# Decoder layer: the two rows that each token fetches from the routed experts are added to X by VectorE in two instructions, and GpSimd no longer adds them to each other

## The chip, the cores and the metric

The kernel runs on one core of a Trainium2 chip. The metric is the device time of one execution in microseconds (us), the median of several runs. The engines are named as in the profile: PE is TensorE (PEld its weight loads), DVE is VectorE, ACT is ScalarE, POOL is GpSimd, SP is SyncE. Each engine works through its own list of instructions in order, and engines wait for each other through semaphores.

## What is computed

The reference is two decoder layers over 64 sequences of 128 tokens of width 128. Each layer adds a gated cross attention to x, and then a gated feed-forward part:

```python
x = x + tanh(g_xattn[0]) * L0_xattn(layernorm(x), ctx, mask, ...)
x = x + tanh(g_ffn[0])   * L0_ffn(layernorm(x), ...)    # 8 experts, 2 per token
x = x + tanh(g_xattn[1]) * L1_xattn(layernorm(x), ctx, ...)
x = x + tanh(g_ffn[1])   * L1_ffn(layernorm(x), ...)
# in L0_ffn, the routed part:
y = einsum('te,eth->th', wdense, eo)     # two of the 8 weights are not zero
return y + shared
```

So the routed part of L0_ffn adds two weighted expert rows to every token. The change concerns this sum.

## The kernel before

The kernel is written engine by engine, with the order of each engine's instructions laid down by hand. It runs three blocks one after the other. The first is the cross attention of layer 0. The second is the mixture of experts; it leaves the weighted expert rows in a DRAM tensor `routed_out` and, in the SBUF tile `homes`, the two row numbers of every token. The third block, from 502 us of the profiled span on, does both parts of layer 1. Its first half ("the c part", to about 930 us) does cross attention and its feed-forward layer, its second half ("the d part") the last feed-forward part. `X`, a tile of 128 partitions (tokens) by 64 sequences by 128 values, stays in SBUF throughout.

The c part works on groups of four sequences: NG = 16 groups, tiles of 128 x 512. It is a software pipeline. In step k every engine's `group(k)` issues pieces of up to six groups: group k is fetched, group k-1 gets its first layer norm (norm 0), self attention, second layer norm (norm 1) and queries, group k-2 its scores and softmax, group k-3 its output projection, third norm (norm 2) and first feed-forward matmuls, group k-4 the fourth norm (norm 3), group k-5 the add to X. A norm has three parts on three engines: DVE computes the moments (`lean_moments`, L296 to L306, the last of which writes `c_ln_vareps`), POOL raises it to the power -1/2 and forms the shift (`lean_pool`, L313 and L315), ACT applies both (`lean_apply`, L322).

The steps that the change touches:

- `fetch(c, g, half)` on POOL (L2540 to L2549): four times per group, two indirect DMAs each, of a row per token from `routed_out` into `yr[:, g % 2, c]` (`c_yr` in the profile). `c` is 0 for the first and 1 for the second row of a token. `got[g % 2]` counts what has landed; the group's eight transfers raise it by 16 * 8.
- `sum_routed(g)` on POOL (L2551 to L2554): first thing in POOL's `group(g + 1)`, it waits for all eight transfers, adds the second rows to the first and raises `yr_ready`.
- `add_routed(g)` on DVE (L2660 to L2663): last thing in DVE's `group(g)`, it waits for `yr_ready`, adds the sum to X, and raises `xr_ready`.
- `moments0(g)` on DVE, in `group(g + 1)` behind `biggest` and `below_biggest` of an older group (L2736 and L2744, which read the scores from PE), computes the moments of norm 0 from X.
- In POOL's `group(k)` the order is: `sum_routed(k-1)`, two fetches, norm 0 of k-1, `last(k-5)` (L2576, L2578), two fetches, norm 2, two fetches, `residual2` (L2568), norm 1 of k-1, two fetches, norm 3, `residual1(k-1)` (L2561).

Of the kernel before, what the change touches and what calls it, by code (L numbers as in the profile page):

```python
# [16 lines left out]
GB = 4  # L17
# [5 lines left out]
def later(g, n):  # L23

    return not isinstance(g, int) or g >= n
# [16 lines left out]
def flamingo_gated(nc, x, ctx_tokens, mask, g_xattn, g_ffn, W, diagonal, gate_w, wg, wu, wd, swg, swu, swd,  # L42
# [13 lines left out]
    def sem(name):  # L56

        s = nc.alloc_semaphore(name=name)
        sems_of_phase.append(s)
        return s  # L60
# [7 lines left out]
    def sb(stack, name, shape, dt=F32):  # L68
        return stack.enter_context(nc.sbuf_tensor(name, shape, dt))
# [4 lines left out]
    with top:  # L74
# [16 lines left out]

        weights_b = ExitStack()
        E, _, INTER = wg.shape
        SH = swg.shape[1]
        ST = -(-SH // P)
# [212 lines left out]
        def lean_pool(pool, g, slot, tiles, sems):  # L308

            _, _, vareps, rstd_t, shift_t, negmean = (t[:, slot] for t in tiles)  # L310
            _, _, moments, rstd, shift, _ = sems
            pool.wait_ge(moments, g + 1)
            pool.tensor_tensor(rstd_t, vareps, half_neg[:, :], ALU.pow).then_inc(rstd, 1)  # L313
            pool.wait_ge(rstd, g + 1)
            pool.tensor_tensor(shift_t, negmean, rstd_t, ALU.mult).then_inc(shift, 1)  # L315
# [394 lines left out]
        with ExitStack() as st:  # L710
# [181 lines left out]
            def on(g):  # L892

                return 0 <= g < NG
# [898 lines left out]
        with ExitStack() as st:  # L1793
# [28 lines left out]
            yr = sb(st, "c_yr", [P, 2, 2, GB, D])  # L1822
# [70 lines left out]
            inv_ready = sem("c_inv_ready")  # L1893
            ivT_done = sem("c_invT_done")
            pads_zeroed = sem("c_pads_zeroed")
            yr_ready = sem("c_routed_summed")
            xr_ready = sem("c_routed_added")
            tp_done, tp_ready = sem("c_probsT_done"), sem("c_probsT_ready")
            pv_done, pvc_ready, ca_ready = sem("c_pv_done"), sem("c_pv_copied"), sem("c_ca_ready")
# [8 lines left out]
            got = [sem("c_routed_even"), sem("c_routed_odd")]  # L1908
# [74 lines left out]
            def bcast(t):  # L1983
                return t[:, :].unsqueeze(1).broadcast_to([P, GB, D])

            with nc.Block() as block:
# [549 lines left out]
                @block.gpsimd  # L2536
                def _(pool):

                    def fetch(c, g, half):

                        if g >= 2:
                            pool.wait_ge(yr_ready, g - 1)
                            pool.wait_ge(xr_ready, g - 1)
                        for b in (2 * half, 2 * half + 1):
                            pool.indirect_dma_start(  # L2545
                                out=yr[:, g % 2, c, b, :], out_offset=None, in_=ys,
                                in_offset=bass.IndirectOffsetOnAxis(
                                    ap=homes[:, c, g * GB + b:g * GB + b + 1], axis=0)).then_inc(got[g % 2], 16)

                    def sum_routed(g):  # L2550
                        s = g % 2  # L2551
                        pool.wait_ge(got[s], 16 * 2 * GB * (g // 2 + 1))
                        pool.tensor_tensor(yr[:, s, 0, :, :], yr[:, s, 0, :, :], yr[:, s, 1, :, :], ALU.add)\  # L2553
                            .then_inc(yr_ready, 1)  # L2554

                    def residual1(g):

                        pool.wait_ge(n1_ready, g + 1)
                        if g >= 2:
                            pool.wait_ge(y2_ready, g - 1)  # L2560
                        pool.tensor_tensor(r1[:, g % 2, :, :], n1[:, :, :], bcast(rows_bc[:, G1, :]), ALU.mult)\  # L2561
                            .then_inc(r1_ready, 1)

                    def residual2(g):
                        pool.wait_ge(n2_ready, g + 1)
                        if g >= 1:
                            pool.wait_ge(y3_ready, g)
                        pool.tensor_tensor(r2[:, :, :], n2[:, :, :], bcast(rows_bc[:, G2, :]), ALU.mult)\  # L2568
                            .then_inc(r2_ready, 1)

                    def last(g):

                        pool.wait_ge(n3_ready, g + 1)
                        if later(g, 1):
                            pool.wait_ge(x_ready, g)
                        pool.tensor_tensor(o3[:, :, :], n3[:, :, :], bcast(g3), ALU.mult).then_inc(o3_ready, 1)  # L2576
                        pool.wait_ge(o3_ready, g + 1)
                        pool.tensor_tensor(o3[:, :, :], o3[:, :, :], bcast(b3), ALU.add).then_inc(o3b_ready, 1)  # L2578

                    def norm(i, g):  # L2580
                        lean_pool(pool, g, g % 2, lns[i], sems[i])

                    def group(k):
                        if k == 0:
                            constants()
                        if k == NG + 2:
                            pool.wait_ge(xr_ready, NG)
                            d_norm(0, 0)
                        if on(k - 1):
                            sum_routed(k - 1)  # L2590
                        if on(k):
                            fetch(0, k, 0)
                        if on(k - 1):
                            norm(0, k - 1)
                        if on(k - 5):
                            last(k - 5)
                        if k == 4:
                            pads()
                        if on(k):
                            fetch(1, k, 0)  # L2600
                        if on(k - 3):
                            norm(2, k - 3)
                        if k == NG + 2:
                            d_norm(1, 1)
                        if on(k):
                            fetch(0, k, 1)
                        if on(k - 3):
                            residual2(k - 3)
                        if on(k - 1):
                            norm(1, k - 1)  # L2610
                        if on(k):
                            fetch(1, k, 1)
                        if on(k - 4):
                            norm(3, k - 4)
                        if on(k - 1):
                            residual1(k - 1)

                    def constants():
                        pool.memset(pr[:, :, HM:HM + 1], 0.0).then_inc(pads_zeroed, 1)
                        pool.memset(ones[:, :], 1.0)  # L2620
                        pool.memset(ones_bf[:, :], 1.0)
                        pool.memset(big[:, :], BIG).then_inc(ones_ready, 1)

                    def pads():
                        pool.memset(xh[:, :, :, :].bitcast(F32), 0.0)
                        pool.memset(xl[:, :, :, :].bitcast(F32), 0.0).then_inc(d_padded, 1)

                    def d_norm(g, slot):
                        _, _, vareps, rstd_t, _, negmean = (t[:, slot] for t in dln)
                        _, _, d_var, d_rstd, _, _ = lnD  # L2630
                        pool.wait_ge(d_var, g + 1)
                        pool.tensor_tensor(rstd_t, vareps, half_neg[:, :], ALU.pow).then_inc(d_rstd, 1)  # L2632
                        pool.wait_ge(d_rstd, g + 1)
                        if g >= 1:
                            pool.wait_ge(za_ready, g)
                        for b in range(GB):
                            i = pool.tensor_scalar(dxn[:, b, :], X[:, g * GB + b, :], negmean[:, b:b + 1],
                                                   rstd_t[:, b:b + 1], ALU.add, ALU.mult)
                        i.then_inc(dnormed, 1)

                    def d_group(g, slot, nxt, nxt2):
                        if nxt2 is not None:
                            d_norm(nxt2, slot)
                        if later(g, 1) is False:
                            last(NG - 1)


                    for k in range(NG + 4):
                        group(k)
                    over_groups(pool, d_group, lambda: None)  # L2650

                @block.vector
                def _(v):
# [4 lines left out]
                        lean_moments(v, g, g % 2, src, lns[i], sems[i])  # L2658

                    def add_routed(g):  # L2660
                        v.wait_ge(yr_ready, g + 1)
                        xg = X[:, g * GB:(g + 1) * GB, :]
                        v.tensor_tensor(xg, xg, yr[:, g % 2, 0, :, :], ALU.add).then_inc(xr_ready, 1)  # L2663

                    def moments0(g):
                        v.wait_ge(xr_ready, g + 1)
# [189 lines left out]
                    def group(k):  # L2856
# [58 lines left out]
                        if on(k):  # L2915
                            add_routed(k)
# [137 lines left out]
```

## Time and profile before

| | us |
|---|---|
| three runs | 1153.14, 1156.54, 1156.83 |
| median | 1156.54 |
| the profiled execution, its own time | 1158.96 |
| its span (first to last instruction) | 1157.3 |

| engine | busy in the span, us | share |
|---|---|---|
| PE | 989.0 | 85% |
| DVE | 937.8 | 81% |
| ACT | 766.5 | 66% |
| POOL | 620.9 | 54% |

The shares are means over three blocks that differ. From 641 to 881 us the c part repeats one pattern with a period of about 23.9 us, so there one period is read in place of the average. A row of the timeline gives start, duration, engine, line, operation, output<-input, shapes and count; a bracket at its end tells how long the engine had been idle just before and what released it.

### The profile page before, as it was taken

Reading aid. Unit: us, or ns where it says so; the run is one execution under the profiler, and the core shown is the slowest. Engines: PE = TensorE matmul, PEld = TensorE weight load, DVE = VectorE, ACT = ScalarE, POOL = GpSimd, SP = SyncE. Lnnn points to the kernel's source line nnn. Section 1 sums busy time; section 2 is a strip of 40 time slices with the busy share of each in tenths; the row PEclk is TensorE's granted clock in tenths of the full one; section 3 lists DMA queues with packets and bytes.
Section 4 is the critical chain, followed back from the end, with each engine's and each line's share of the span. In section 5 each row is a group of like instructions: output and inputs, shape, how many; then the busy total and the mean of one; then the engine's idle time right before and its main releaser. Section 6 shows DMA issues by size and latency. Waiting matters only on the chain.

```text
span 1157.3 us, 22607 instructions
## 1 busy us (share of the span) xinstructions
PE 989.0 (85%) x6235; PEld 745.0 (64%) x6273; DVE 937.8 (81%) x3093; ACT 766.5 (66%) x1638; POOL 620.9 (54%) x718
## 2 busy tenths in 40 slices
PE   4886698888749999962799999999999988999997
PEld 3665576767537888851466666666666666777775
DVE  4996699888747888866889988998989867888885
ACT  3664687766537777732477777777777756777775
POOL 2220478787724444446578888888886353323220
PEclk9998799999969999985699999999999999999998
DMA  3546432323368888832122211222121000010000
GB/s 105 134 130 143 125 92 83 91 82 92 115 188 269 271 281 279 277 107 46 27 38 39 39 35 32 39 38 38 35 35 26 1 1 10 19 29 19 20 28 28
DMA packets 129716, 100.91 MB, mean 87 GB/s; under 512 B 64600, under 2 KB 107392, under 8 KB 129616
## 3 DMA queue, kind: packets, MB, share of 16 engines
q1 hardware_dynamic: 115664, 57.31, 18.9%
q0 software_dynamic: 13952, 42.42, 12.4%
q8 instruction: 44, 0.72, 0.3%
q14 instruction: 56, 0.46, 0.1%
HBM read 43.57 MB, written 30.56 MB: 64 GB/s over the span
## 4 chain that ended last, share of the span: by engine, by line
PE 23%; DVE 13%; POOL 8%; issue 7%; ACT 3%; DMA 1%; DVEq 0%; POOLq 0%; ACTq 0%
PE c_psS L2272 3%; PE c_psS L2273 3%; PE c_psS L2274 3%; POOL c_yr L2545 3%; PE c_bA L2175 3%; POOL c_ln_rstd L313 3%; DVE c_ln_stats L296 2%; PE c_psO L2119 2%; DVE c_mx L2736 2%; PE c_psS L2093 2%; POOL c_yr L2553 1%; ACT c_n L322 1%; DVE c_sc L2744 1%; PE c_bB L2144 1%; DVE d_hm L2957 1%
## 5 line engine op out<-in xcount | busy, mean ns | idle before, releaser
L2545 POOL DMA_INDIRECT c_yr<-routed_out,homes x128 | 134.7, 1052 | 40.8 <-issue 38.4
L1418 POOL DMA_INDIRECT routed_rows<-b_xnw,b_slots x128 | 125.0, 977 | 47.5 <-issue 36.1
L322 ACT ACTIVATE c_n<-c_y,c_ln_shift,c_ln_rstd 128x128 f32<-128x128 f32 x192 | 79.1, 488 | 35.8 <-POOL c_ln_shift L315 35.7
L1445 POOL TENSOR_TENSOR b_hl<-b_hf,b_hh 128x512 fp32r<-128x512 f32 x40 | 51.6, 1290 | 87.9 <-ACT b_hh L1350 87.9
L313 POOL TENSOR_TENSOR c_ln_rstd<-c_ln_vareps,half_neg 128x4 f32<-128x4 f32 x64 | 67.6, 1056 | 46.1 <-DVE c_ln_vareps L306 45.5
L2272 PE MATMUL c_psS<-d_wkh,d_xl 128*128 128x512 f32 x192 | 88.6, 461 | 0.7
L2632 POOL TENSOR_TENSOR lnD_rstd<-lnD_vareps,half_neg 128x4 f32<-128x4 f32 x16 | 16.2, 1014 | 121.6 <-DVE lnD_vareps L306 121.6
L2491 ACT ACTIVATE c_kbd<-c_kbd,d_big,d_hsc 128x512 f32<-128x512 f32 x64 | 52.0, 813 | 38.8 <-DVE d_hsc L2963 38.8
L2273 PE MATMUL c_psS<-d_wkl,d_xh 128*128 128x512 f32 x192 | 76.4, 398 | 0.0
L2274 PE MATMUL c_psS<-d_wkh,d_xh 128*128 128x512 f32 x192 | 76.2, 397 | 0.0
L2175 PE MATMUL c_bA<-c_l2T,c_hT 128*128 128x128 f32 x512 | 62.2, 275 | 4.2 <-issue 2.4
L2175 PEld LDWEIGHTS c_bA<-c_l2T,c_hT 128*128 128x128 f32 x512 | 61.1, 192 | 0.4
L2093 PE MATMUL c_psS<-c_kbd,c_qT 64*128 64x308 f32 x256 | 53.3, 494 | 7.9 <-DVE c_sc L2744 7.1
L2353 ACT ACTIVATE c_pT<-c_psP 103x384 f32<-103x384 f32 x128 | 55.1, 485 | 6.6 <-PE c_psP L2106 6.2
L2119 PE MATMUL c_psO<-c_pT,c_vp 103*64 103x128 f32 (+1 forms) x768 | 57.5, 286 | 0.2 <-ACT c_pT L2353 0.2
L2119 PEld LDWEIGHTS c_psO<-c_pT,c_vp 103*64 103x64 f32 (+1 forms) x768 | 41.7, 139 | 24.6 <-issue 21.0
L2106 PEld LDWEIGHTS c_psP<-ident,c_pr 128*103 128x103 f32 x384 | 47.6, 173 | 15.4 <-issue 9.1
L2106 PE MATMUL c_psP<-ident,c_pr 128*103 128x128 f32 x384 | 55.2, 281 | 0.0
L2736 DVE TENSOR_REDUCE c_mx<-c_psS 128x8 f32<-128x616 f32 x64 | 50.8, 793 | 4.4 <-PE c_psS L2093 4.4
L2753 DVE TENSOR_REDUCE c_sm<-c_pr 128x8 f32<-128x616 f32 x64 | 50.3, 786 | 4.9 <-ACT c_pr L2345 3.9
L2957 DVE TENSOR_REDUCE d_hm<-c_kbd 128x1 f32<-128x512 f32 x64 | 43.7, 683 | 12.9 <-ACT c_kbd L2484 12.1
L2744 DVE TENSOR_TENSOR c_sc<-c_psS,c_mx 128x616 f32<-128x616 f32 x64 | 50.9, 795 | 1.1
(395 smaller groups left out, 3264.6 us busy)
## 6 DMA issues: line engine op xcount, KB each, us to landing
b_wc<-b_we POOLq DMA_DIRECT2D x40, 624.0 KB, 4.0
b_xnw<-routed_rows SPq DMA_DIRECT2D x40, 258.0 KB, 4.0
routed_out<-b_yw SPq DMA_DIRECT2D x40, 256.0 KB, 2.6
X<-in_x SPq DMA_DIRECT2D x16, 256.0 KB, 3.1
out_x<-X SPq DMA_DIRECT2D x16, 256.0 KB, 2.3
ctxs<-in_ctx SPq DMA_DIRECT2D x16, 154.0 KB
mski<-in_mask_BxS_if SPq DMA_DIRECT2D x16, 154.0 KB, 4.3
ctxv<-in_ctx SPq DMA_DIRECT2D x16, 154.0 KB
```

What stands on the lines that cost most here:

```text
L313: pool.tensor_tensor(rstd_t, vareps, half_neg[:, :], ALU.pow).then_inc(rstd, 1)
L322: i = act.activation(dst(b), src(b), ACT.Identity, bias=shift_t[:, slot, b:b + 1], scale=rstd_t[:, slot, b:b + 1])
L1418: pool.indirect_dma_start(out=xs, out_offset=bass.IndirectOffsetOnAxis(ap=slots[:, c, g * GB + b:g * GB + b + 1], axis=0), in_=xnw[:, g % ...
L2093: i = pe.matmul(psS[:, k, 0:HB], qT[half, slot, b * P:(b + 1) * P], kbd[half, slot, b, k * HB:(k + 1) * HB], start=True, stop=True)
L2106: i = pe.transpose(psP[0:CH, k, c * P:(c + 1) * P], pr[:, b % 2, at_key:at_key + CH], ident[:, :])
L2119: i = pe.matmul(psO[k * DB:(k + 1) * DB, b * P:(b + 1) * P], vp[0:chunk[c], slot, b, k, c, :], pT[0:chunk[c], b % 2, k, c, :], start=(c == ...
L2175: i = pe.matmul(at(bA, b), hT[:, f, b * P:(b + 1) * P], l2T[:, f, :], start=False, stop=(b == GB - 1 and f == FT - 1))
L2272: pe.matmul(psH[b % 2][:, :], lo, wkh[:, k, :], start=False, stop=False)
L2273: pe.matmul(psH[b % 2][:, :], h, wkl[:, k, :], start=False, stop=False)
L2274: i = pe.matmul(psH[b % 2][:, :], h, wkh[:, k, :], start=False, stop=(k == TAPS - 1))
L2545: pool.indirect_dma_start(out=yr[:, g % 2, c, b, :], out_offset=None, in_=ys, in_offset=bass.IndirectOffsetOnAxis(ap=homes[:, c, g * GB + ...
L2736: v.tensor_reduce(mx[:, b % 2, :].rearrange("p (k h) -> p k h", k=2), s4, AX.X, ALU.max)\
```

## The change

`sum_routed` and its semaphore go. `add_routed` now waits for the transfers themselves (`got`), adds the first rows to X, waits for that instruction by a new semaphore `xr_first`, and adds the second rows to X; only this second add raises `xr_ready`. A fetch into a buffer used two groups earlier waits for `xr_ready` alone.

```diff
-            yr_ready = sem("c_routed_summed")
+            xr_first = sem("c_first_routed_added")
...
                     def fetch(c, g, half):
                         if g >= 2:
-                            pool.wait_ge(yr_ready, g - 1)
                             pool.wait_ge(xr_ready, g - 1)
...
-                    def sum_routed(g):
-                        s = g % 2
-                        pool.wait_ge(got[s], 16 * 2 * GB * (g // 2 + 1))
-                        pool.tensor_tensor(yr[:, s, 0, :, :], yr[:, s, 0, :, :], yr[:, s, 1, :, :], ALU.add)\
-                            .then_inc(yr_ready, 1)
...
-                        if on(k - 1):
-                            sum_routed(k - 1)
...
                     def add_routed(g):
-                        v.wait_ge(yr_ready, g + 1)
+                        v.wait_ge(got[g % 2], 16 * 2 * GB * (g // 2 + 1))
                         xg = X[:, g * GB:(g + 1) * GB, :]
-                        v.tensor_tensor(xg, xg, yr[:, g % 2, 0, :, :], ALU.add).then_inc(xr_ready, 1)
+                        v.tensor_tensor(xg, xg, yr[:, g % 2, 0, :, :], ALU.add).then_inc(xr_first, 1)
+                        v.wait_ge(xr_first, g + 1)
+                        v.tensor_tensor(xg, xg, yr[:, g % 2, 1, :, :], ALU.add).then_inc(xr_ready, 1)
```

On POOL, in a step in the middle of the c part, this is the stretch from the last two fetches of a group to norm 0 of the same group. Before:

```order
L2545 DMA c_yr<-routed_out,homes 128x128 x2
L313 TENSOR_TENSOR c_ln_rstd<-c_ln_vareps,half_neg 128x4
L315 TENSOR_TENSOR c_ln_shift<-c_ln_negmean,c_ln_rstd 128x4
L2561 TENSOR_TENSOR c_r<-c_n,c_rows 128x512
L2553 TENSOR_TENSOR c_yr<-c_yr 128x512
L2545 DMA c_yr<-routed_out,homes 128x128 x2
L313 TENSOR_TENSOR c_ln_rstd<-c_ln_vareps,half_neg 128x4
```

The same stretch of POOL after the change (the file is seven lines shorter, so L2561 is now L2554, and L2545 is L2544):

```order
L2544 DMA c_yr<-routed_out,homes 128x128 x2
L313 TENSOR_TENSOR c_ln_rstd<-c_ln_vareps,half_neg 128x4
L315 TENSOR_TENSOR c_ln_shift<-c_ln_negmean,c_ln_rstd 128x4
L2554 TENSOR_TENSOR c_r<-c_n,c_rows 128x512
L2544 DMA c_yr<-routed_out,homes 128x128 x2
L313 TENSOR_TENSOR c_ln_rstd<-c_ln_vareps,half_neg 128x4
```

The add of 128x512 between `residual1` and the next two fetches is gone, and those fetches follow `residual1` at once.

On DVE this is the end of one step and the start of the next, from the last row sums of the softmax (`c_sm`) to the moments of norm 0. Before:

```order
L2753 TENSOR_REDUCE c_sm<-c_pr 128x8
L2759 RECIPROCAL c_iv<-c_sm 128x8
L2763 COPY c_iv<-c_iv 128x128
L2663 TENSOR_TENSOR X<-X,c_yr 128x512
L2736 TENSOR_REDUCE c_mx<-c_psS 128x8
L2744 TENSOR_TENSOR c_sc<-c_psS,c_mx 128x616
L296 BN_STATS c_ln_stats<-X 128x6 x4
```

And after the change:

```order
L2746 TENSOR_REDUCE c_sm<-c_pr 128x8
L2752 RECIPROCAL c_iv<-c_sm 128x8
L2756 COPY c_iv<-c_iv 128x128
L2654 TENSOR_TENSOR X<-X,c_yr 128x512
L2656 TENSOR_TENSOR X<-X,c_yr 128x512
L2729 TENSOR_REDUCE c_mx<-c_psS 128x8
L2737 TENSOR_TENSOR c_sc<-c_psS,c_mx 128x616
L296 BN_STATS c_ln_stats<-X 128x6 x4
```

One instruction has come in, of the same form as the one before it. Nothing else changes its place on these two engines, and nothing on PE, ACT and SP.

## Rows read from the trace of the kernel before

**Rows 1.** Tile view of c_yr: duration in ns min/median/max, starts; wait; landing.

```profile
L2553 POOL TENSOR_TENSOR c_yr<-c_yr x16: 1260/1270/1277, 525.6 to 880.3; 128x512 f32<-128x512 f32 x16
...
  DVE X L2663: 20.9, 13
...
DMA to landing us min/median/max: 2.5/2.7/4.2
```

**Rows 2.** Timeline of DVE, one period around 786 us.

```profile
784.64 0.23 DVE L2763 COPY c_iv<-c_iv 128x128 f32<-128x128 f32 x1
786.03 0.69 DVE L2663 TENSOR_TENSOR X<-X,c_yr 128x512 f32<-128x512 f32 x1 [1.16 <-POOL c_yr L2553]
786.64 0.79 DVE L2736 TENSOR_REDUCE c_mx<-c_psS 128x8 f32<-128x616 f32 x1
...
789.57 0.16 DVE L306 TENSOR_SCALAR c_ln_vareps<-c_ln_mv 128x4 f32<-128x4 f32 x1
...
799.94 1.69 DVE L305 TENSOR_SCALAR c_ln_negmean<-c_ln_mv 128x4 f32<-128x4 f32 x1
801.54 0.16 DVE L306 TENSOR_SCALAR c_ln_vareps<-c_ln_mv 128x4 f32<-128x4 f32 x1
```

**Rows 3.** Timeline of POOL in the same period.

```profile
781.10 0.95 POOL L2545 DMA_INDIRECT c_yr<-routed_out,homes  x1 [0.30 <-issue]
...
783.49 1.26 POOL L2561 TENSOR_TENSOR c_r<-c_n,c_rows 128x512 f32<-128x512 f32 x1
784.72 1.27 POOL L2553 TENSOR_TENSOR c_yr<-c_yr 128x512 f32<-128x512 f32 x1
786.16 1.47 POOL L2545 DMA_INDIRECT c_yr<-routed_out,homes  x1 [0.17 <-POOL c_yr L2553]
...
789.81 1.04 POOL L313 TENSOR_TENSOR c_ln_rstd<-c_ln_vareps,half_neg 128x4 f32<-128x4 f32 x1 [0.92 <-DVE c_ln_vareps L306]
...
800.31 1.28 POOL L2568 TENSOR_TENSOR c_r<-c_n,c_rows 128x512 f32<-128x512 f32 x1
801.78 1.05 POOL L313 TENSOR_TENSOR c_ln_rstd<-c_ln_vareps,half_neg 128x4 f32<-128x4 f32 x1 [0.19 <-DVE c_ln_vareps L306]
```

**Rows 4.** Timeline of PE in the same period: the scores that L2736 reads.

```profile
785.18 0.79 PE L2093 MATMUL c_psS<-c_kbd,c_qT 64*128 64x308 f32 x4
```

**Rows 5.** Timeline of all engines, group 0, 525 to 535 us.

```profile
525.59 1.26 POOL L2553 TENSOR_TENSOR c_yr<-c_yr 128x512 f32<-128x512 f32 x1 [1.62 <-DMA c_yr<-routed_out,homes]
526.88 0.69 DVE L2663 TENSOR_TENSOR X<-X,c_yr 128x512 f32<-128x512 f32 x1 [4.04 <-POOL c_yr L2553]
...
529.00 0.17 DVE L306 TENSOR_SCALAR c_ln_vareps<-c_ln_mv 128x4 f32<-128x4 f32 x1
...
529.68 1.05 POOL L313 TENSOR_TENSOR c_ln_rstd<-c_ln_vareps,half_neg 128x4 f32<-128x4 f32 x1
...
534.24 0.16 DVE L2811 TENSOR_SCALAR d_mean<-c_psS 128x2 f32<-128x2 f32 x1 [0.31 <-PE c_psS L2184]
```

**Rows 6.** Timeline of DVE, groups 1, 3 and 4.

```profile
546.52 0.69 DVE L2663 TENSOR_TENSOR X<-X,c_yr 128x512 f32<-128x512 f32 x1 [3.81 <-POOL c_yr L2553]
...
594.56 0.55 DVE L2763 COPY c_iv<-c_iv 128x128 f32<-128x128 f32 x1
...
617.38 1.28 DVE L2763 COPY c_iv<-c_iv 128x128 f32<-128x128 f32 x1
```

**Rows 7.** Timeline of all engines, 530.5 to 532.5 us: adds of DVE beside a fetch.

```profile
530.58 0.42 DVE L2704 TENSOR_TENSOR c_o<-c_n,d_cb 128x256 f32<-128x256 f32 x1
...
531.22 1.02 POOL L2545 DMA_INDIRECT c_yr<-routed_out,homes  x1 [0.16 <-issue]
...
531.63 0.43 DVE L2709 TENSOR_TENSOR c_o<-c_o,d_cb 128x256 f32<-128x256 f32 x1
```

**Rows 8.** Timeline of DVE, the add of the last group.

```profile
881.62 0.69 DVE L2663 TENSOR_TENSOR X<-X,c_yr 128x512 f32<-128x512 f32 x1 [1.33 <-POOL c_yr L2553]
```

**Rows 9.** Timeline of PE behind it.

```profile
883.91 0.79 PE L2093 MATMUL c_psS<-c_kbd,c_qT 64*128 64x308 f32 x4 [0.47 <-DVE c_sc L2744]
```

## The prediction, made before the changed kernel was run

> **What bounds the kernel now.** I first read the share of each engine: PE is busy 85% of the span, DVE 81%, and POOL only 54%. From these means one would say that POOL has time to spare and that DVE should get no more work. The chain of work that ended last says otherwise for the c part: from 641 to 881 us it runs in each period through POOL's norms, fetches and `sum_routed` into DVE's `add_routed`. So I read one period on the timelines of DVE, POOL and PE.
>
> On DVE the last copy of the softmax part ends at 784.87 us; then DVE stands idle for 1.16 us until POOL's sum is there, adds it to X, and goes on with `biggest` [rows 2]. On POOL, `residual1` ends at 784.75 us and `sum_routed` starts the moment before, at 784.72, without any wait; it takes 1.27 us [rows 3]. So it is the sum itself that DVE waits for, and not the transfers: they had landed by 784.72, or POOL would have waited. After the add the loop closes in three steps. The moments of norm 0 are ready at 789.73, 3.0 us after the end of the add [rows 2]. POOL has waited 0.92 us for them; from 789.81 it then works without a pause until `residual2` ends at 801.59, which is 11.78 us [rows 3]. DVE gets to the negated mean of norm 1 at 799.94, but this small instruction takes 1.69 us there and ends with `residual2`; its variance then starts POOL's norm 1 at 801.78 [rows 2, 3]. From there DVE works without a wait to the next add, and POOL to its next sum; the two come there within 0.1 us of each other, as they did in the rows above.
>
> The idle time of DVE before the add is 20.9 us in 13 of the 16 groups [rows 1]. Groups 0 and 1 have 4.04 and 3.81 of it, in the filling of the pipeline [rows 5, 6]; the other eleven groups (5 to 15) share 13.05 us, 1.19 us each. Groups 2 to 4 show no wait, because there the copy ahead of the add is itself held up while POOL sums: 0.55 and 1.28 us in groups 3 and 4 [rows 6] instead of 0.23 [rows 2].
>
> **What the change takes away.** POOL loses one instruction of 1.27 us per group [rows 1]. That alone would be worth nothing to POOL, which waits for norm 0 anyway; it then waits longer. What counts is that DVE no longer waits for it.
>
> **What it adds.** DVE gets a second add of the same shape, 0.69 us, and a wait of DVE for its own first add. The nearest row for that wait is in group 0: the add ends at 527.57 and the moments that depend on it, whose last instruction is at 529.00 [rows 5], follow within 0.04 us. I take 0.03 us. The new wait for the transfers costs nothing as long as they land before DVE comes. The last fetch of the group is issued at 781.10; with the median landing of 2.7 us it is there at 783.8, with the longest, 4.2, at 785.3 [rows 1, 3]; the bound of 784.72 from above is tighter. DVE's next instruction can start at 784.78 (instructions that don't wait overlap the one ahead by some 0.09 us; `biggest` starts at 786.64 behind an add that ends at 786.72 [rows 2]). Queued behind this wait is all of DVE's next step, so a late landing would be paid in full.
>
> **The sum of one group.** Both adds: 784.78 + 0.69 + 0.03 + 0.69 = 786.19, against 786.72 before: 0.53 us sooner. Then `biggest` may start at 786.11. Its scores are done on PE at 785.97 [rows 4], and PE's place there hangs on norm 1 and not on the add, so the gain could be at most 0.67 and 0.53 fits below it. From there the loop is as before: 3.0 us on DVE, 11.78 on POOL, and then DVE's work up to the next add. POOL gets to the fetch ahead of norm 0 1.3 us sooner, but norm 0 holds it until DVE's moments come; so POOL as well moves by 0.53 and not by 1.27.
>
> What may take something back is the time around the second add. POOL now issues its fetch while DVE adds, where before it stood behind an add. A fetch that starts beside an add takes 1.47 us where one alone takes 0.95 [rows 3]. It has about 4 us until norm 0, and hides. The other way round, the second add could wait for the fetch. One add of DVE in the trace starts inside a fetch, at 531.63 inside the one from 531.22 to 532.24; it takes 0.43 us, and the same form without a fetch beside it takes 0.42 [rows 7]. So the bounds are 0 and a whole fetch, 0.95 to 1.47, and I take 0 to 0.05, by the row of the same operation: 0.50 us a group, 5.5 us in eleven.
>
> The Trainium skill, page "SBUF — State Buffer", section "SBUF: two separate sides", says that VectorE and GpSimd share a pair of ports, held exclusively for the whole of an instruction, and that a VectorE instruction with two SBUF inputs contends for it with a GpSimd instruction that reads SBUF. Both adds are such instructions. By that rule the sum on POOL and the copies on DVE shut each other out, and in groups 3 and 4 the trace agrees (0.55 and 1.28 us against 0.23). What it would make of the second add is the rival of the held add below.
>
> **The ends of the c part.** In group 0 DVE waits for POOL, and POOL for the transfers until 525.59. Adds from there end at 527.00 instead of 527.57, and the moments at 528.60 instead of 529.17 [rows 5]. POOL's norm 0 started only at 529.68, since the sum and two fetches stood ahead of it; now it can start at 528.67, 1.0 us sooner. DVE's next dependent instruction, the mean at 534.24, had waited 0.31 us for PE; DVE itself gets there 0.57 sooner, so the gain is 0.57 + 0.31 = 0.88 at most. I take 0.9. In group 1 the wait is hidden, as the scores come later than the add. In groups 2 and 3 the second add costs more than the freed copy returns, some 0.1 us each, and in group 4 it returns 0.35 (1.05 us freed, 0.72 added): together +0.1. The last group gains as the others (its wait is 1.33 us [rows 8]), limited by PE's wait of 0.47 [rows 9]. The d part doesn't touch the change and moves as a whole.
>
> Sum: 5.5 + 0.9 + 0.1 = 6.5 us. Made against the profiled execution that is 1158.96 - 6.5 = 1152.5. That execution is 2.4 us above the median, and I take the same gain from the median: 1156.54 - 6.5 = **1150.0 us**. A difference under 0.3%, 3.5 us, is about what can't be told from no change here: the three runs differ by that much.
>
> **Rivals.**
>
> *As above*: chance 0.62, 1148 to 1153 us.
>
> *The wait only changes its name* (0.21). DVE waits for the transfers instead of the sum. If they land 0.5 us after 784.78, which the longest landing of 4.2 would do, a group gains nothing, and only group 0's 0.9 us is left: 1155.6. Against it speaks that in eleven groups POOL's sum, with the same wait, was not held up at a time at which DVE will ask; for it, that POOL and DVE come to this point within 0.1 us of each other, so that little has to shift. A second add that is held for part of a fetch gives the same.
>
> *The second add is held behind the fetch* (0.12), slower. POOL's fetch starts 0.17 to 0.30 us behind the instruction ahead of it [rows 3], so at about 785.0, inside the first add. If it takes what the two share when the first add ends, and is as long as the 1.47 us of the one beside an add, the second add starts with its end at 786.5 and ends at 787.2, 0.5 us later than the add now (786.72). In 13 groups (3 to 15) that is 6.1 us, less 0.9 at the start: 1161.7. It decides from a hold of 0.5 us on. For it speaks the fetch of 1.47 us, which shows that adds and fetches do disturb each other; against it the add of 0.43 us inside a fetch [rows 7]. By the rule of the page named above this is what one would expect if a fetch counts as an instruction that reads SBUF; the add at 531.63 does not bear that out.
>
> *The held negated mean comes free as well* (0.05). If POOL's order shifts against DVE so that the negated mean of norm 1 gets in ahead of `residual2`, DVE gains up to 1.5 us there. But POOL's norm 1 stays behind `residual2` (at best 0.19 sooner), and `biggest` then waits for the scores; 0.3 us a group more is all that is left: 1146.5.
>
> **How the numbers follow.** 1150.0 is the likeliest. Up to 1157 takes in the unchanged case; beyond it lies the slower rival and a little more, below 1147 the last one: 1147 to 1157. Faster by over 0.3%: 0.62 + 0.05 = 0.67; the same 0.21; slower 0.12.
>
> **What would show it.** In a period of the changed trace the first add starts without an idle time ahead of it, the second within 0.05 us behind the first, both at 0.69; the period is 0.5 us shorter than the 23.9 us of before; POOL's wait for norm 0 is about 1.7 us instead of 0.92; the negated mean of norm 1 is still held. An idle time ahead of the first add that ends with a transfer shows the wait that only changes its name, a second add over 0.8 us or a gap between the two the held add. If the gain per group is there but the time is not, something in the d part, which I took as moved and unchanged, would be wrong.

## The result and the profile after

The changed kernel takes 1142.78 us in the median (1140.02 to 1144.24), the kernel before 1155.86. The ratio is 0.9889, with a 95% interval of 0.9869 to 0.991. The change makes the kernel about 13 us faster, with an interval of 10 to 15 us. The forecast was 6.5 us, and the time lies below the range of 1147 to 1157.

The chain of work that ended last, as shares of the span by engine (part 4 of the page), first of the kernel before and then of the changed one:

```profile
PE 23%; DVE 13%; POOL 8%; issue 7%; ACT 3%; DMA 1%; DVEq 0%; POOLq 0%; ACTq 0%
```
```profile
PE 30%; DVE 13%; issue 5%; ACT 4%; POOL 3%; DMA 0%; ACTq 0%; DVEq 0%; POOLq 0%
```

POOL's share falls from 8% to 3% and PE's rises to 30%. This does not mean that POOL has left the loop: a kernel below (second wait in all fetches) has the same 30% and 3%, and still pays in full for a later start on POOL. The tile view of `c_yr` in the changed kernel, which answers to [rows 1] (L2654 is the first add, L2656 the second; the last line is DVE's idle time ahead of the first add, with the number of groups that have it):

```profile
L2544 POOL DMA_INDIRECT c_yr<-routed_out,homes x128: 941/984/2677, 509.4 to 862.5; - x128
...
L2654 DVE TENSOR_TENSOR X<-X,c_yr x16: 681/684/693, 522.6 to 866.8; 128x512 f32<-128x512 f32 x16
L2656 DVE TENSOR_TENSOR X<-X,c_yr x16: 691/692/694, 523.4 to 867.5; 128x512 f32<-128x512 f32 x16
...
  DVE X L2654: 5.4, 2
```

Of the 20.9 us of idle time in 13 groups [rows 1], 5.4 us in groups 0 and 1 are left. Both adds take 0.69 us. One period on DVE, which answers to [rows 2]:

```profile
774.49 0.23 DVE L2756 COPY c_iv<-c_iv 128x128 f32<-128x128 f32 x1
774.63 0.69 DVE L2654 TENSOR_TENSOR X<-X,c_yr 128x512 f32<-128x512 f32 x1
775.35 0.69 DVE L2656 TENSOR_TENSOR X<-X,c_yr 128x512 f32<-128x512 f32 x1
775.96 0.79 DVE L2729 TENSOR_REDUCE c_mx<-c_psS 128x8 f32<-128x616 f32 x1
...
778.89 0.16 DVE L306 TENSOR_SCALAR c_ln_vareps<-c_ln_mv 128x4 f32<-128x4 f32 x1
...
789.38 1.24 DVE L305 TENSOR_SCALAR c_ln_negmean<-c_ln_mv 128x4 f32<-128x4 f32 x1
790.53 0.15 DVE L306 TENSOR_SCALAR c_ln_vareps<-c_ln_mv 128x4 f32<-128x4 f32 x1
...
797.62 0.68 DVE L2654 TENSOR_TENSOR X<-X,c_yr 128x512 f32<-128x512 f32 x1
```

The first add follows the copy without a gap, the second the first within 0.03 us, and `biggest` the second at once. The next group's add is 22.99 us later, where the period was 23.85. The same period on POOL, which answers to [rows 3]:

```profile
773.32 1.27 POOL L2554 TENSOR_TENSOR c_r<-c_n,c_rows 128x512 f32<-128x512 f32 x1
774.75 1.48 POOL L2544 DMA_INDIRECT c_yr<-routed_out,homes  x1 [0.16 <-issue]
...
779.13 1.05 POOL L313 TENSOR_TENSOR c_ln_rstd<-c_ln_vareps,half_neg 128x4 f32<-128x4 f32 x1 [1.65 <-DVE c_ln_vareps L306]
...
786.65 0.20 POOL L315 TENSOR_TENSOR c_ln_shift<-c_ln_negmean,c_ln_rstd 128x4 f32<-128x4 f32 x1
787.00 1.01 POOL L2544 DMA_INDIRECT c_yr<-routed_out,homes  x1 [0.16 <-issue]
...
789.28 1.30 POOL L2561 TENSOR_TENSOR c_r<-c_n,c_rows 128x512 f32<-128x512 f32 x1
790.76 1.05 POOL L313 TENSOR_TENSOR c_ln_rstd<-c_ln_vareps,half_neg 128x4 f32<-128x4 f32 x1 [0.18 <-DVE c_ln_vareps L306]
```

POOL waits 1.65 us for norm 0, as forecast (1.7). But from the start of norm 0 (779.13) to the end of `residual2` (790.58) it needs 11.45 us, where it was 11.78 [rows 3]. These 0.33 us were not in the forecast. They are found in one place, the start of the fetch behind norm 2. In the kernel before it looked like this (timeline of POOL):

```profile
797.31 0.19 POOL L315 TENSOR_TENSOR c_ln_shift<-c_ln_negmean,c_ln_rstd 128x4 f32<-128x4 f32 x1
798.02 1.01 POOL L2545 DMA_INDIRECT c_yr<-routed_out,homes  x1 [0.51 <-issue]
```

POOL stood idle for 0.51 us ahead of this fetch, and stands idle for 0.16 us now (787.00). The change takes one of two semaphore waits away from the fetch.

Where the time went, by the starts of the same instructions in the two traces (us):

| stretch | before | after | gained |
|---|---|---|---|
| first fetch to the mean in group 0 (before at 534.24, after at 530.30) | 21.84 | 20.90 | 0.94 |
| from there to the add of group 2 (573.17, 568.13) | 38.93 | 37.83 | 1.10 |
| to the add of group 4 (618.62, 613.51) | 45.45 | 45.38 | 0.07 |
| to the add of group 15 (881.62, 866.75) | 263.00 | 253.24 | 9.76 |
| to the first moments of the d part (924.68, 910.53) | 43.06 | 43.78 | -0.72 |

That is 11.15 us. The spans differ by 15.4 us (1157.3 and 1141.9); the rest lies in stretches whose instructions are the same: the first fetch starts at 509.4 instead of 512.4, and the d part takes 231.4 instead of 232.6 us. Over all the traces of this document the first fetch starts anywhere from 507.4 to 513.6, and the d part takes 230.5 to 232.6, so I count only the 11 us as the change's own; 11.15 of 1156 is a ratio of 0.990, inside the interval.

How the gain splits at group 2 is not stable. In a second trace of the changed kernel the second and third rows of the table are 38.74 and 44.34 us, with gains of 0.19 and 1.11 in place of 1.10 and 0.07; their sum holds (83.21 and 83.08 us, against 84.38 before).

### The profile page after: what moved, and what is told of

It reads as the page before. It is cut to its first block, busy times and chain, and to the rows that moved or that the text cites. A ratio compares the mean times of both kernels' runs of the same rounds, so it can differ in the third digit from the quotient of the medians.

```text
span 1141.9 us, 22589 instructions
## 1 busy us (share of the span) xinstructions
PE 993.5 (87%) x6273; PEld 745.7 (65%) x6273; DVE 940.1 (82%) x3109; ACT 765.9 (67%) x1638; POOL 603.4 (53%) x702
## 4 chain that ended last, share of the span: by engine, by line
PE 30%; DVE 13%; issue 5%; ACT 4%; POOL 3%; DMA 0%; ACTq 0%; DVEq 0%; POOLq 0%
PE c_psO L2119 4%; PE c_psS L2273 3%; PE c_psS L2274 3%; PE c_psS L2272 3%; PE c_bA L2175 2%; PE c_psS L2093 2%; DVE c_ln_stats L296 2%; ACT c_n L322 2%; POOL c_ln_rstd L313 2%; PE c_bB L2082 1%; PE c_bC L2165 1%; PE c_bB L2144 1%; PE c_psP L2106 1%; DVE c_mx L2729 1%; PE c_psS L2269 1%
## 5 line engine op out<-in xcount | busy, mean ns | idle before, releaser
L2544 POOL DMA_INDIRECT c_yr<-routed_out,homes x128 | 133.6, 1043 | 30.7 <-issue 30.7
```

What stands on the lines that cost most here:

```text
L2544: pool.indirect_dma_start(out=yr[:, g % 2, c, b, :], out_offset=None, in_=ys, in_offset=bass.IndirectOffsetOnAxis(ap=homes[:, c, g * GB + ...
```

## Experiments

The theory after the result: a period gains 0.53 us because DVE no longer waits (as forecast), and 0.33 us because the fetch between norm 2 and `residual2` lost its second wait, which the loop runs through. The rival: the further gain comes from POOL being freer, in some way that has nothing to do with the wait. A second question is whether the freed POOL is worth nothing by itself, as I had written, and a third what the second add costs.

Periods are half the distance from the first add of group 12 to that of group 14 in each trace. Each ratio is to the kernel before, run beside the kernel of its row; as these pairs ran on several chips, ratios are to be compared rather than medians.

| run | period, us | median, us | ratio to before | 95% interval |
|---|---|---|---|---|
| before | 23.85 | 1156 | 1 | |
| the changed kernel | 22.99 | 1142.78 | 0.9889 | 0.9869 to 0.9910 |
| changed, second wait in all fetches | 23.32 | 1148.56 | 0.9925 | 0.9906 to 0.9944 |
| changed, second wait behind norm 2 only | 23.35 | 1149.47 | 0.9934 | 0.9916 to 0.9951 |
| changed, second wait in the other fetches | 22.98 | 1144.28 | 0.9887 | 0.9865 to 0.9909 |
| before, one wait in the fetches | 23.51 | 1150.56 | 0.9950 | 0.9933 to 0.9966 |
| changed, idle add on POOL | 24.05 | 1157.68 | 1.0006 | 0.9991 to 1.0022 |
| changed, idle fills on POOL | 22.98 | 1145.74 | 0.9909 | 0.9890 to 0.9927 |
| changed, one add only | 22.89 | 1142.99 | 0.9888 | 0.9870 to 0.9906 |
| changed, norm 1 ahead of residual2 | 22.59 | 1137.77 | 0.9854 | 0.9832 to 0.9876 |
| changed, residual2 behind the fetches | 22.58 | 1139.37 | 0.9867 | 0.9845 to 0.9888 |
| the changed kernel again | 22.98 | 1145.24 | 0.9911 | 0.9897 to 0.9926 |
| norm 1 ahead of residual2 again | 22.60 | 1140.51 | 0.9870 | 0.9853 to 0.9888 |

**The second wait given back to all fetches.**

```diff
                         if g >= 2:
+                            pool.wait_ge(xr_first, g - 1)
                             pool.wait_ge(xr_ready, g - 1)
```

> The changed kernel with a second wait given back to every fetch (on the semaphore of the first add, which is always met earlier than the other). Theory: the fetch with two waits starts 0.51 us behind the norm ahead of it and the one with a single wait 0.16 us, and this 0.35 us ahead of residual2 is part of the loop. Then the period goes from 22.99 us back by 0.33 to about 23.3, and the time rises by about 4 to 4.5 us over the changed kernel (ratio to before about 0.993). Rival: the part of the gain that I had not forecast comes from the freed POOL in some other way (less contention, earlier fetches); then the period stays at 22.99 and the ratio at 0.989.

The period is 23.32, 0.53 us below before and 0.33 above the changed kernel. So with two waits in the fetch, as it was, the change is worth in each group what the forecast had for the adds, and the difference is the wait.

**The second wait only in the fetch behind norm 2, and only in the other three.** Shown is the first of the two; the second has `!=` in place of `==`.

```diff
+                            if (c, half) == (0, 1):
+                                pool.wait_ge(xr_first, g - 1)
                             pool.wait_ge(xr_ready, g - 1)
```

> The second wait only in the one fetch call that stands between norm 2 and residual2 on POOL. Theory: all of the 0.33 us a period comes from this place, so the period is about 23.3 us and the ratio to before about 0.993, as with the wait in all four. Rival: what counts is the number of waits on POOL in total; then a quarter of the effect of the wait in all four, under 0.1 us a period.

> The second wait in the other three fetch calls of a step, not in the one between norm 2 and residual2. Theory: these wait beside a long instruction of POOL or have slack behind them (norm 0 waits 1.65 us for DVE; the transfers land before DVE asks), so the period stays at 22.99 to 23.05 us and the ratio at 0.989. Rival (number of waits): three quarters of the effect of the wait in all four, about 0.25 us a period, ratio about 0.992.

The timeline of POOL with the wait behind norm 2 only; the first fetch is the one behind norm 1, the second the one behind norm 2:

```profile
773.71 1.03 POOL L2546 DMA_INDIRECT c_yr<-routed_out,homes  x1 [0.16 <-issue]
...
791.11 0.20 POOL L315 TENSOR_TENSOR c_ln_shift<-c_ln_negmean,c_ln_rstd 128x4 f32<-128x4 f32 x1
791.82 1.01 POOL L2546 DMA_INDIRECT c_yr<-routed_out,homes  x1 [0.51 <-issue]
```

And with the wait in the other three; here the first fetch is the one behind norm 2, the second the one behind norm 1:

```profile
787.09 1.01 POOL L2546 DMA_INDIRECT c_yr<-routed_out,homes  x1 [0.16 <-issue]
...
792.69 1.03 POOL L2546 DMA_INDIRECT c_yr<-routed_out,homes  x1 [0.51 <-issue]
```

The same 0.35 us costs the whole 0.35 us of a period behind norm 2 (23.35) and nothing behind norm 1 (22.98). In the remaining two places a fetch stands behind an instruction of 1.27 us, and there it starts 0.16 us later with one wait and with two. So it is the place that counts, not the number of waits.

**The kernel before with one wait.**

```diff
                         if g >= 2:
-                            pool.wait_ge(yr_ready, g - 1)
                             pool.wait_ge(xr_ready, g - 1)
```

> The kernel before, with POOL's sum and one add on DVE, but the fetch waits for one semaphore instead of two (the one left implies the other). Theory: the loop of before runs through the same stretch of POOL, so the period falls from 23.86 by 0.33 to about 23.5 us and the time by 4 to 4.5 us, ratio about 0.996; the two parts add up to the whole change. Rival: the wait costs something only when POOL's sum is gone; then the period stays at 23.86 and the ratio at 1.000.

The timeline of POOL behind norm 2 in this kernel:

```profile
791.35 0.20 POOL L315 TENSOR_TENSOR c_ln_shift<-c_ln_negmean,c_ln_rstd 128x4 f32<-128x4 f32 x1
791.70 1.01 POOL L2544 DMA_INDIRECT c_yr<-routed_out,homes  x1 [0.16 <-issue]
```

The period falls by 0.34 us with POOL's sum in its old place. The two parts of the change add up: 0.34 and 0.53, and the whole is 0.86.

**An idle add on POOL at the place of the old sum.** It adds constants into a new tile that nobody reads.

```diff
                         if k == NG + 2:
                             pool.wait_ge(xr_ready, NG)
                             d_norm(0, 0)
+                        if on(k - 1):
+                            pool.tensor_tensor(idle_sum[:, :, :], bcast(rows_bc[:, G1, :]), bcast(rows_bc[:, G2, :]),
+                                               ALU.add)
```

> The changed kernel with an add of 128x512 put back on POOL at the place of the old sum, on constant rows into a tile that nobody reads; DVE still adds both rows and waits only for the transfers. Theory: POOL's freed 1.27 us is worth nothing by itself, only DVE's wait counts, so the period stays at 22.99 us (POOL's wait for norm 0 falls from 1.65 to about 0.3) and the ratio at 0.989. Rival (the Trainium skill, page SBUF — State Buffer, section SBUF: two separate sides: a VectorE instruction with two SBUF inputs and a GpSimd instruction that reads SBUF exclude each other): DVE's first add starts beside this instruction and is held to its end, some 1.2 us a period; the period goes to about 24.2 us and the time to 1156 to 1160 us, ratio 1.00 or above.

The theory for this run falls, and its rival is right. The timelines of DVE and of POOL in this kernel:

```profile
787.36 0.23 DVE L2760 COPY c_iv<-c_iv 128x128 f32<-128x128 f32 x1
787.50 1.77 DVE L2658 TENSOR_TENSOR X<-X,c_yr 128x512 f32<-128x512 f32 x1
789.30 0.69 DVE L2660 TENSOR_TENSOR X<-X,c_yr 128x512 f32<-128x512 f32 x1
```
```profile
786.18 1.27 POOL L2555 TENSOR_TENSOR c_r<-c_n,c_rows 128x512 f32<-128x512 f32 x1
787.41 1.30 POOL L2584 TENSOR_TENSOR c_idle_sum<-c_rows 128x512 bf16<-128x512 f32 x1
...
793.08 1.05 POOL L313 TENSOR_TENSOR c_ln_rstd<-c_ln_vareps,half_neg 128x4 f32<-128x4 f32 x1 [1.65 <-DVE c_ln_vareps L306]
```

Nobody waits for the idle add, and yet DVE's first add takes 1.77 us instead of 0.69: it is held while POOL adds, and ends at 789.27, 0.56 us behind the end of POOL's add (788.71). POOL itself has not become the bound, as it still waits 1.65 us for norm 0. The 1.08 us go straight into the period (24.05 against 22.99), and with the second add on top the kernel is no faster than the one before. So it is not enough that DVE doesn't wait for an add of POOL in this place: the add has to be gone.

**Idle fills on POOL in the same place,** to tell whether POOL's time or its reading does it.

```diff
+                        if on(k - 1):
+                            pool.memset(idle_sum[:, :, :], 0.0).then_inc(idle_half, 1)
+                            pool.wait_ge(idle_half, k)
+                            pool.memset(idle_sum[:, :, :], 0.0)
```

> As the run with the idle add on POOL, but POOL is kept busy at the same place by two fills of 128x512 (0.53 us each in the trace of before) that read no SBUF. Theory: the idle add held DVE's first add because it reads SBUF, not because POOL's time was taken; then the first add takes 0.69 us here, the period stays at 22.99 us and the ratio at 0.989. Rival: any instruction of POOL at this place holds DVE's add or puts off POOL's own chain; then the first add is held to the end of the fills, the period goes to 23.8 to 24.1 us and the ratio to 0.998 or above.

The timelines of DVE and of POOL:

```profile
775.94 0.65 DVE L2762 COPY c_iv<-c_iv 128x128 f32<-128x128 f32 x1
776.08 0.69 DVE L2660 TENSOR_TENSOR X<-X,c_yr 128x512 f32<-128x512 f32 x1
```
```profile
775.99 0.52 POOL L2585 MEMSET c_idle_sum<- 128x512 bf16 x1
776.56 0.52 POOL L2587 MEMSET c_idle_sum<- 128x512 bf16 x1
...
780.59 1.04 POOL L313 TENSOR_TENSOR c_ln_rstd<-c_ln_vareps,half_neg 128x4 f32<-128x4 f32 x1 [0.92 <-DVE c_ln_vareps L306]
```

The first add takes 0.69 us beside two fills, the period is 22.98, and norm 0 still finds POOL waiting. The copy ahead of the add is shown with 0.65 us instead of 0.23, but the add starts 0.14 us behind the copy's start, as in the changed kernel. POOL's time is free in this place; an add of POOL that reads SBUF is not.

The Trainium skill, page "SBUF — State Buffer", section "SBUF: two separate sides", says just this: a VectorE instruction with two SBUF inputs is locked out by a GpSimd instruction only if that one reads SBUF. In these two runs the trace agrees, with 1.77 against 0.69 us.

**One add only.** The second rows are left out of the sum in this kernel.

```diff
-                        v.tensor_tensor(xg, xg, yr[:, g % 2, 0, :, :], ALU.add).then_inc(xr_first, 1)
-                        v.wait_ge(xr_first, g + 1)
-                        v.tensor_tensor(xg, xg, yr[:, g % 2, 1, :, :], ALU.add).then_inc(xr_ready, 1)
+                        v.tensor_tensor(xg, xg, yr[:, g % 2, 0, :, :], ALU.add).then_inc(xr_ready, 1)
```

> The changed kernel without the second add; the second rows are fetched but left out of the sum. Theory: the second add costs its 0.72 us only as far as PE's scores are there sooner; they are done at 775.82 in a period in which the next reduction starts at 775.96, so the period falls by 0.1 to 0.15 us only, and the time by 1 to 2 us (ratio about 0.988). Rival: the add is in the loop with its whole length; then 0.7 us a period and 9 to 10 us (ratio about 0.981).

The timeline of DVE:

```profile
770.16 0.68 DVE L2653 TENSOR_TENSOR X<-X,c_yr 128x512 f32<-128x512 f32 x1
771.39 0.80 DVE L2726 TENSOR_REDUCE c_mx<-c_psS 128x8 f32<-128x616 f32 x1 [0.55 <-PE c_psS L2092]
```

The period is 0.10 us shorter, and the time is not to be told from that of the changed kernel. Without the second add DVE waits 0.55 us for PE's scores. So of the 0.72 us that the second add takes, 0.6 lie in time in which DVE would wait for PE.

**`residual2` moved on POOL.** One instruction of the loop is still held: the negated mean of norm 1 takes 1.24 us beside `residual2`. Two orders let norm 1 go first. The diff shows the one; in the other `residual2` stands one place further down, behind `fetch(1, k, 1)`.

```diff
-                        if on(k - 3):
-                            residual2(k - 3)
                         if on(k - 1):
                             norm(1, k - 1)
+                        if on(k - 3):
+                            residual2(k - 3)
                         if on(k):
                             fetch(1, k, 1)
```

> The changed kernel with residual2 and norm 1 exchanged on POOL. Theory: the negated mean of norm 1 on DVE takes 1.24 us instead of 0.17 because residual2 runs beside it, and this 1.07 us is part of the loop; with norm 1 first POOL goes on as soon as the mean is there, and the period falls by 0.5 to 1.0 us, limited by PE, which is busy 22.05 of 22.99 us; time 6 to 12 us lower than the changed kernel, ratio 0.979 to 0.984. Rival: residual2 then runs beside the negated mean of norm 3 and the copies behind it and holds those, or PE's scores set the period anyway; period 22.9 to 23.0, ratio 0.989.

> The changed kernel with residual2 moved two places further down on POOL, behind norm 1 and the two fetches that follow it. Theory: as with norm 1 and residual2 exchanged, and the fetches that DVE's next add needs are not put off; period 0.5 to 1.0 us shorter. Rival: residual2 now stands close ahead of norm 3 and residual1 and holds the copies and the add to X of DVE at the end of its step; then the gain is given back there, period 22.9 us or more.

The timelines of DVE and of POOL with norm 1 first:

```profile
784.43 0.17 DVE L305 TENSOR_SCALAR c_ln_negmean<-c_ln_mv 128x4 f32<-128x4 f32 x1
...
786.60 0.73 DVE L305 TENSOR_SCALAR c_ln_negmean<-c_ln_mv 128x4 f32<-128x4 f32 x1
...
791.04 0.80 DVE L2746 TENSOR_REDUCE c_sm<-c_pr 128x8 f32<-128x616 f32 x1 [0.20 <-ACT c_pr L2345]
```
```profile
784.76 1.05 POOL L313 TENSOR_TENSOR c_ln_rstd<-c_ln_vareps,half_neg 128x4 f32<-128x4 f32 x1 [0.41 <-DVE c_ln_vareps L306]
...
786.04 1.27 POOL L2561 TENSOR_TENSOR c_r<-c_n,c_rows 128x512 f32<-128x512 f32 x1
```

The mean of norm 1 is free (0.17 us). `residual2` now holds the mean of norm 3 instead, but for 0.73 us. The period falls by 0.4 us, less than the 0.5 to 1.0 that I had expected; both orders come out the same, 22.6 us. DVE now waits 0.20 us for ACT ahead of the row sums of the softmax, where it did not wait in the same place of the changed kernel; whether that is what limits the gain was not tried.

To compare the first of the two orders with the changed kernel on one chip, both ran again.

> The changed kernel itself once more, on the same chip as the kernel with norm 1 ahead of residual2: ratio 0.987 to 0.991, period 22.99 us.

> The kernel with norm 1 ahead of residual2 on POOL once more, beside the changed kernel: the period of 22.61 us against 22.99, over some 13 groups, is 5 us; ratio 0.984 to 0.986. If the order of the two is worth nothing, the ratio is that of the changed kernel.

0.9870 (0.9853 to 0.9888) against 0.9911 (0.9897 to 0.9926): the intervals don't meet. So norm 1 ahead of `residual2` is faster than the changed kernel, 1140.51 against 1145.24 us; the other order (0.9867) cannot be told from it.

## Why the prediction was wrong

- **The loop, and DVE's wait in it.** Right. The idle time is gone, the adds stand as they were placed (second add within 0.03 us, both 0.69), and the gain of one group from the adds is 0.53 us when the fetch is left as it was (23.85 to 23.32).
- **The step that failed: "From there the loop is as before: 3.0 us on DVE, 11.78 on POOL".** The 11.78 us contain a fetch with two waits, and the diff takes one of them away. I named the row (POOL's work from norm 0 to `residual2`) and put this edit at nothing, without a reason. It is worth 0.34 us a group in the kernel before and 0.33 in the changed one, two thirds as much again as the 0.50 that I had put in the sum. Over eleven groups 0.53 and 0.33 make 9.5 us; from group 4 to group 15 it was 9.76, where the sum had 5.5.
- **"That alone would be worth nothing to POOL" and "What counts is that DVE no longer waits for it."** The first holds: POOL kept busy by fills costs nothing (22.98). The second is only half of the reason, without harm to the sum. With an add of POOL in the old place that nobody waits for, nothing of the change's gain is left (1.0006). DVE's add and POOL's exclude each other, as the longer copies of groups 3 and 4 [rows 6] had suggested for copies.
- **The second add.** I costed it at 0.72 us a group on DVE's path and took a bound of 0.67 from PE's scores for the gain. Both hold. Between 0.53 and 0.67 lie 0.14 us, all that the second add can cost beyond PE's scores; in the changed trace it is the same (the scores are done at 775.82, `biggest` starts at 775.96), and without the second add the period falls by 0.10 us.
- **The wait for the transfers.** Right: no idle time ahead of the add from group 2 on.
- **The start and the end.** Up to the mean of group 0 the gain is 0.94 us, forecast 0.88. From there to group 4 it is 1.17 (1.30 in the second trace), forecast 0.1; that groups 2 to 4 alone show 0.07 in the first trace is chance. The term of 0.1 was also summed too high: by [rows 6] the freed copy of group 3 returns 0.32 of the 0.72 us, so that group would lose up to 0.4 and not 0.1. The removed wait is enough for what was missed: in the kernel before with one wait this stretch takes 83.08 us as well, one trace against one of 84.38. In the last stretch 0.72 us are lost, where I had the last group gain like the others. That is the length of the second add, but the kernel with one add takes 43.92 us there, no less than the 43.78 of the changed kernel; the cause stays open.
- **The rivals.** The held second add did not come: 0.69 us in all 16 groups, beside fetches of up to 1.48 us. The wait did not change its name. The negated mean of norm 1 did not come free either, but it is held for 1.24 instead of 1.69 us, as POOL gets to `residual2` sooner. That this rival had 0.3 us a group more, and 0.33 came, is a coincidence: the source is the wait.

## What to carry to other kernels

Read every line of a diff as an edit with a price, the waits too. A redundant wait on a fetch that stands behind a short instruction put off its start by 0.35 us here, and behind a long one by nothing; the kernel paid for it only in the one place that its loop runs through. An add on GpSimd that nobody waits for can still stand in the way, if it reads SBUF while VectorE adds two tiles of SBUF. And a step that fills time in which its engine would wait for another costs only what sticks out: 0.72 us of adding cost 0.10.

## What the runs showed of the hardware that I had not expected

- A fetch on POOL with one wait starts 0.16 us behind a norm (its last instruction takes 0.2 us), and with two 0.51 us, although the adds that it waits for had ended some 35 us earlier. Behind an instruction of 1.27 us it is 0.16 us with one and with two.
- DVE's add of 128x512 with both inputs in SBUF takes 0.69 us beside a fetch or a fill of POOL, and 1.77 us beside an add of POOL that started 0.1 us sooner.
